# Query transfers of the later sequence pairs issued from ScalarE, two in a slot

## The edit

SyncE no longer issues the query transfers of pairs 1 to 3. ScalarE issues them in its slots 9 to 14 of the pair before, two transfers in each, after what it does in the slot for the exponential, the values and the normalised rows, and ahead of the copy of slot 9. The waits ahead of them, the transfers, their sizes and the counts of the semaphores are as before. The keys stay with SyncE.

```diff
-        def lay_queries(eng, m):
+        def lay_queries(eng, m, part_slot):
 
             eng.wait_ge(S("q_parts"), m + 1)
             if m == 1:
                 eng.wait_ge(S("rows_cleared"), 32)
             else:
                 eng.wait_ge(S("max_in_q"), WINDOW * (m - 1))
-            for part_slot, part in enumerate(Q_PARTS):
-                for j in range(2):
-                    r0 = 64 * j + HD * part_slot
-                    eng.dma_start(qs[r0:r0 + HD, m % 2, :, :], parts(m, 0, part)[half[j]]).then_inc(S("q_laid"), 16)
+            for j in range(2):
+                r0 = 64 * j + HD * part_slot
+                eng.dma_start(qs[r0:r0 + HD, m % 2, :, :], parts(m, 0, Q_PARTS[part_slot])[half[j]])\
+                   .then_inc(S("q_laid"), 16)
...
                     if boundary is not None:
                         turn_masks(sp, m)
-                    if m:
-                        lay_queries(sp, m)
...
                             m = p.job(t + 1, 1, 1)
                             if m is not None:
                                 first(m, n)
+                    for part_slot in range(len(Q_PARTS)):
+                        m = p.job(9 + part_slot, 1, 1)
+                        if m is not None:
+                            lay_queries(a, m, part_slot)
                     m = p.job(9, -1)
                     if m is not None:
                         a.wait_ge(S("attT_ps"), m + 1)
```

## The computation

```python
q = _split_heads(query @ Wq + bq, B, S)
k = _split_heads(key @ Wk + bk, B, S)
v = _split_heads(value @ Wv + bv, B, S)
score = jnp.einsum('bhqd,bhkd->bhqk', q, k) / np.sqrt(HEAD_DIM)
weights = jax.nn.softmax(score, axis=-1)
attn = jnp.einsum('bhqk,bhkd->bhqd', weights, v)
out = attn.transpose(0, 2, 1, 3).reshape(B, S, D)
return out @ Wo + bo
```

## Baseline

| | before |
|---|---|
| median of 3 runs | 2014.19 us (2007.7 to 2015.65) |
| profiled execution | 2008.95 us |
| span in the profile | 2007.1 us |
| TensorE busy | 1471.7 us (73%) |
| VectorE busy | 1216.0 us (61%) |
| ScalarE busy | 936.5 us (47%) |
| mean granted TensorE clock | 0.847 |

### One profiled run, no edit

One profiled execution on the slowest core, in us unless ns is written; L12 is line 12 of the kernel. 1 busy time (PEld: TensorE's weight loads), 2 busy tenths in 40 slices (PEclk: granted clock), 3 DMA queues, 4 the chain that ended last, 5 costly groups with the idle time before them and its releaser, 6 DMA issues. The chain is left out here.

```text
span 2007.1 us, 32067 instructions
## 1 busy us (share of the span) xinstructions
PE 1471.7 (73%) x11252; PEld 894.9 (45%) x11270; DVE 1216.0 (61%) x4008; ACT 936.5 (47%) x2009; POOL 385.7 (19%) x410
## 2 busy tenths in 40 slices
PE   4998878852772657999346589999993994578874
PEld 2554334431661443443124346666662882343432
DVE  6666458854223656776666567777665223557866
ACT  3554257643220224555452167777761441126645
POOL 3320021112556004330011000000002555012100
PEclk9999889975996767999557689999995996669995
DMA  3130013211552002330010000000003562002400
GB/s 116 41 49 11 0 22 49 33 32 34 140 123 58 1 0 63 56 56 9 18 54 1 11 6 7 7 6 7 7 1 93 184 198 55 3 16 37 56 6 21
DMA packets 58686, 84.52 MB, mean 42 GB/s; under 512 B 8352, under 2 KB 46496, under 8 KB 58016
## 3 DMA queue, kind: packets, MB, share of 16 engines
q1 hardware_dynamic: 48384, 46.54, 11.2%
q0 software_dynamic: 10144, 35.93, 6.5%
HBM read 51.18 MB, written 9.18 MB: 30 GB/s over the span
## 5 line engine op out<-in xcount | busy, mean ns | idle before, releaser
L627 DVE TENSOR_REDUCE maxs<-ps 128x4 f32<-128x1024 f32 x192 | 234.8, 1223 | 73.9 <-PE ps L941 72.6
L765 ACT ACTIVATE L_xattn_probs<-ps 128x1024 f32<-128x1024 f32 x192 | 196.6, 1024 | 93.4 <-PE ps L963 88.8
L3364 ACT ACTIVATE wide_pr<-wide_sc,wide_nm 128x256 f32<-128x256 f32 x256 | 127.0, 497 | 12.7 <-DVE wide_nm L3299 12.1
L941 PE MATMUL ps<-keys,L_xattn_qs 64*128 64x256 bf16 x768 | 75.5, 275 | 39.6 <-DVE maxs L627 24.3
L979 PE MATMUL ps<-L_xattn_probs,values 128*32 128x256 f32 x1536 | 103.6, 388 | 0.0
L3271 DVE CUSTOM_DVE_ANT_0 wide_sc<-ps,wide_mask 128x256 f32<-128x256 f32 x256 | 93.7, 419 | 9.6 <-PE ps L3389 8.6
L3294 DVE COPY wide_prT<-ps 128x512 f32<-128x512 f32 x64 | 44.3, 692 | 81.4 <-PE ps L3402 81.2
L1462 POOL DMA_INDIRECT moe_xs<-normed,moe_table x92 | 87.1, 946 | 28.0 <-issue 28.0
L963 PE MATMUL ps<-L_xattn_qm,keys 64*128 64x256 bf16 x768 | 75.1, 273 | 7.3 <-ACT L_xattn_probs L765 6.4
L3309 DVE TENSOR_SCALAR wide_pr<-wide_pr,wide_inv 128x256 f32<-128x256 f32 x256 | 75.5, 349 | 1.8
L1868 DVE SCALAR_TENSOR_TENSOR moe_z_sb<-ps,moe_wt,moe_a_sb 128x256 f32<-128x256 f32 x46 | 22.2, 484 | 89.7 <-ACT moe_a_sb L1900 89.7
(11 more groups left out here) (637 smaller groups left out, 3812.5 us busy)
## 6 DMA issues: line engine op xcount, KB each, us to landing
keys<-L_xattn_k_parts SPq DMA_DIRECT2D x108, 64.0 KB
L_xattn_qs<-L_xattn_q_parts SPq DMA_DIRECT2D x108, 64.0 KB
expert_out<-moe_y SPq DMA_DIRECT2D x46, 128.0 KB
weights<-in_packed_L_xattn SPq DMA_DIRECT2D x2, 1316.0 KB, 7.3
keys<-L_attn_k_parts SPq DMA_DIRECT2D x36, 64.0 KB
L_attn_qs<-L_attn_q_parts SPq DMA_DIRECT2D x36, 64.0 KB
normed<-moe_xn SPq DMA_DIRECT2D x2, 1024.0 KB, 4.8
wide_mask<-in_mask SPq DMA_DIRECT2D x8, 256.0 KB, 2.7
```

Source lines behind the costliest of these rows:

```text
L627: v.tensor_reduce(nm, ps[:, BANK_M:BANK_M + 2, :].rearrange("p j (t n) -> p j t n", t=2), AX.X, ALU.max, negate=True).then_inc(S("m_used"), 1)
L765: a.activation(probs[:, s % RING, :, :, :].rearrange("p j t n -> p j (t n)"), ps[:, BANK_P:BANK_P + 2, :], ACT.Exp, scale=HD ** -0.5)\
L941: mm = pe.matmul(ps[:, BANK_M + j, c + c0:c + c1], qs[half[j], m % 2, gp, q0:q0 + P], kk[half[j], m % 2, gp, b * SEQ + c0:b * SEQ + c1], s ...
L3364: ins = a.activation(pr[:, s % 3, j, qt, :], sc[:, s % 2, j, qt, :], ACT.Exp, bias=nm[:, s % 2, n:n + 1], accum_out=sums[:, s % 2, n:n + 1])
```

## Measured

Run time went up by 2.2%.

The kernel got slower: 2054.82 us median (2048.26 to 2057.32) against 2009.7 us of the kernel before, timed beside it (2004.49 to 2015.65). The ratio is 1.022, 95% interval 1.0201 to 1.0238; the difference of the medians is 45.1 us. The profiled execution's span went from 2007.1 to 2050.5 us, 43.4 us more, and its mean granted clock from 0.847 to 0.838. ScalarE's busy time hardly moved (936.5 to 937.8 us), because issuing a transfer isn't counted as busy; what the change costs has to be read from waits.

A forecast was written before the change was run, and what follows sets the result against it. It took TensorE, VectorE and ScalarE to run in step, none with much to spare. Issue delays and new turn waits summed to 21 to 42 us, less up to 9: about 22 more, 2036 us, 8 in 10 between 2008 and 2070.

The forecast's parts named there:

- two issues at 1.3 us: ScalarE's slots 9 to 14: issues behind the copy delay the next exponential, 1 to 2 us a turn, 12 to 24 us.
- second cost: Turns between pairs: last two transfers go out no earlier than slot 14, adding 1 to 2 us, 9 to 18 over nine.
- 4.1 us from issue to landing: Last query transfers, turn shown: issued about 348 to 349, there at 352 to 353, not sooner than 352.05.
- less up to 9 us: Turns between pairs: TensorE's wait for the last query transfer, all the change can remove, at most 9 us.
- The way to the other side: Attentions: keys' backlog holds up queries, issues hide entirely, 9 us won, 2005 us; faster by over 0.5% given 0.10.
- The backlog of the keys: SyncE's transfers: in the strongest case for a gain, the keys' backlog holds up the queries; 9 us won.

## Looking back

### Why the prediction was right in its direction and low in its size

The cause of the 45 us is that ScalarE's issues hold up its exponentials while the query transfers have been tied to its slots, the last two to slot 14. By the start times of the exponentials, slots 9 to 14 got 24.5 us longer and the twelve turns from pair to pair 14.9 us; the two are 39.4 of the 43.4 us between the profiled spans. With nothing changed but the place of the issue, right behind the exponential in place of behind the copy of the weighed values, the kernel took 2021.4 us, 10.2 us over the kernel before. Both halves are needed: small transfers issued by ScalarE at the same places cost nothing while SyncE kept the queries (2011.97 against 2011.25 us), SyncE's queries held to the pace of the slots cost 21.3 us, and the two together 41.7 us.

- The prediction had two issues at 1.3 us, hidden beside an exponential and not hidden behind the copy, for 12 to 24 us in all. That was right, just above the upper end: 1.28 us for two, 24.5 us in all. When ScalarE issued small transfers at the same places and SyncE kept the queries, the slots grew by 22.2 us; with the issues moved ahead of the copy they grew by 1.2. In the change the steps whose issues stand behind a copy grew by 26.2 us; the others, whose issues lie beside an exponential, shrank by 1.7.
- It had the last two transfers no sooner than before in the turn that waited, and a new wait of 1 to 2 us in the others, 9 to 18 us over nine turns. The new waits came, in six turns: all twelve wait now, 1.07 to 2.54 us each, against six before. When SyncE issued the queries at the same pace on its one queue, and ScalarE nothing, the turns lost 23.1 us and the kernel took 21.3 us more.
- For that second cost it took 4.1 us from issue to landing, and this figure is of other transfers, six that clear the tile of the queries. The last query transfer of a turn took 6.7 us in the mean before (3.3 to 10.1) and 3.7 us after. That 4.1 lies so near to 3.7 is luck.
- The step that failed is "less up to 9 us", the wait at the turn before, taken off the sum. That wait was not removed, as the waiting turns still wait: 20.4 us in all in place of 10.7. Nor was it as small: where ScalarE's small transfers made the slots longer and SyncE's query transfers so landed in time, the turns took 15.6 us less than before, with no wait for query transfers left. Taking 9 off, and the middle of what was left, made 22 us of a sum whose two costs alone, at 21 to 42, held the measured 39.4. It had no term for the stretch between L1_xattn and L3_xattn either, 8.7 us longer at a granted clock of 0.80 in place of 0.81.
- The way to the other side was that the issues hide entirely and 9 us are won. The issues can be hidden, by moving them ahead of the copy, but that kernel is still 10.2 us slower: the last transfers still go out in slot 14, and all twelve turns wait for them, 20.0 us in all. Issues that are both hidden and out sooner were not run.
- The backlog of the keys, by which that way had the queries held up, did fall away, as the shorter time to landing shows, but it won nothing: the last transfer goes out 6.9 us later in the pair, counted from the exponential of slot 9, and so lands 3.8 us later. From 334 to 349 us, ahead of one turn of L0_xattn, the transfer engines were 0.57 to 0.59 busy in the kernel before, with keys and then queries back to back on one queue. After, they had gaps.

Windows of that stretch in the kernel before, and then of the stretch ahead of the same turn in the kernel after (stretch, its length, busy us of each engine with the count, granted clock, share of the 16 transfer engines, GB/s):

```profile
338.00:342.00 4.00, 3.41 (x40) 2.12 (x38) 3.70 (x9) 2.43 (x4) 0.00 (x0) 1.00 0.58 68
342.00:346.00 4.00, 3.37 (x48) 1.77 (x46) 3.39 (x9) 2.63 (x4) 0.00 (x0) 1.00 0.59 71
```

```profile
353.00:357.00 4.00, 3.30 (x40) 2.15 (x41) 2.26 (x5) 1.92 (x3) 0.00 (x0) 1.00 0.39 44
357.00:361.00 4.00, 2.83 (x38) 1.22 (x37) 3.01 (x9) 2.44 (x4) 0.00 (x0) 1.00 0.34 70
361.00:365.00 4.00, 2.63 (x32) 1.15 (x30) 3.25 (x8) 2.81 (x5) 0.00 (x0) 1.00 0.31 69
```

The engines stood idle for want of issues, not because two queues crowded them. On this the Trainium skill, "DMA: Bandwidth & Descriptors", section "Issuing engines are not separate DMA queues", says that transfers begun by several engines run on the same 16 transfer engines and interleave, and that a second issuing engine saves only the time to begin them. The trace of the kernel with the issues ahead of the copy agrees: from 896.3 to 899.5 us the packets of ScalarE's queue (q10) took 28.9% of the 16 engines and those of SyncE's (q1) 26.1%, and the share of all was 0.57, no higher than with one queue. In the change itself the packets of the two queues run at once for 0.9 us at most in a turn. The two queues in that stretch (packets, MB, share of the 16 engines):

```profile
q10 hardware_dynamic: 188, 0.17, 28.9%
q1 hardware_dynamic: 94, 0.15, 26.1%
```

### What to carry to other kernels

A transfer issued by a compute engine costs that engine's instruction stream its issue time, here 0.62 us each, and the profile doesn't count it as busy: put it right behind a long instruction, ahead of one that would wait anyway, and never more of it in a step than the step has room for. A transfer that a separate queue would have sent on its own time becomes late when it is tied to the step in which a compute engine gets to it; compare the last issue plus the time to landing with the first use. A longer step can be free as long as something else that is not tied to it ends the stage, and stops being free when that is tied to it too.

### What the runs showed of the hardware that I had not expected

At one turn of L0_xattn the granted clock fell with the change. From 366 to 369 us it was 0.50, the 1.2 GHz level; in the same place before, from 352 to 355 us, it was 1.00. TensorE had been busy 2.63 us in the 4 us ahead of the turn, from 361 to 365, and then waited 1.07 us. Before, it had waited 2.72 us there, busy 0.33 us from 349 to 352, and the clock stayed at 1.00; so a longer wait alone does not lower it, and what does, these runs leave open. Windows of the kernel before, and then of the kernel after:

```profile
349.00:352.00 3.00, 0.33 (x8) 0.00 (x0) 0.39 (x3) 0.84 (x3) 0.00 (x0) 1.00 0.23 27
352.00:355.00 3.00, 2.83 (x24) 1.45 (x24) 2.11 (x6) 2.12 (x4) 0.00 (x0) 1.00 0.00 0
```

```profile
366.00:369.00 3.00, 3.00 (x11) 1.37 (x12) 1.23 (x1) 1.40 (x2) 0.00 (x0) 0.50 0.00 0
369.00:372.00 3.00, 2.88 (x39) 1.35 (x37) 2.12 (x7) 2.00 (x4) 0.00 (x0) 0.96 0.00 0
```

At the lower level the projection right behind the first scores (two matmuls of 128x512) took 2.08 us against 1.13 before, and the step between the two exponentials about it, from 367.06 to 370.33 us, took 3.27 us against 2.16. So a turn that waits can cost more than its wait.
